# A conditioned transformer block on one core: first scale rows from products, heads permuted, stacking awaited by group and issued by SyncE alone, new order of work

### What is the reference?

```python
mod = jax.nn.swish(c) @ w_mod + b_mod
sh_msa, sc_msa, g_msa, sh_mlp, sc_mlp, g_mlp = jnp.split(mod, 6, axis=1)
xn = _ln(x) * (1 + sc_msa[:, None, :]) + sh_msa[:, None, :]
qkv = xn @ w_qkv + b_qkv
q, k, v = ...                       # (B, NH, N, HD) each
q = _ln(q, g_q)
k = _ln(k, g_k)
attn = jax.nn.softmax(jnp.einsum('bhqd,bhkd->bhqk', q, k) * HD ** (-0.5), axis=-1)
o = jnp.einsum('bhqk,bhkd->bhqd', attn, v)
o = o.transpose(0, 2, 1, 3).reshape(B, N, H) @ w_proj + b_proj
x = x + g_msa[:, None, :] * o
xn2 = _ln(x) * (1 + sc_mlp[:, None, :]) + sh_mlp[:, None, :]
h = jax.nn.gelu(xn2 @ w1 + b1, approximate=True)
x = x + g_mlp[:, None, :] * (h @ w2 + b2)
```

### Which lines change?

- The scale and shift rows of sequence 1 too are made by a product with a broadcast left side (`first_scale(1)`); all rows are stored to the scratch at once, later.
- The columns of q and k in the weights are permuted on the host, so that units 0 to 2, 3 to 5 and 6 to 7 lie in blocks 0, 1 and 2 of `qkT`, each filled by 6 DMAs.
- SP issues all 18 stacking DMAs, block by block, each block with its own semaphore; the scores wait for block 0 before unit 0, for block 1 before unit 3, for block 2 before unit 6.
- The order of work on TensorE, ScalarE, VectorE and SP is changed: the square sums and norms of q and k of sequence 1 move ahead of the loop, the splits of w1 and w2 move back (w1 into the loop at p = 0), the w2 load goes behind the first stacking, the layer norm scaling of p + 3 moves ahead of the output normalisation, a down product moves behind the next sequence's first scores.
- `qkT` is filled with its constants by ScalarE, not by GpSimd; weight tails have semaphores of their own.

```diff
-        def stack_rows(engine, s_done, r, q_part, k_part):
-            for h in range(BLOCK_HEADS):
-                at = HALF * (h % 2) + HD * r
+        def stack_rows(engine, s_done, k, r, q_part, k_part):
+            for j in range(2):
+                h, at = 2 * k + j, HALF * j + HD * r
...
+        def scored_before(n, k):
+            return UNITS * (n - 1) + min(BLOCKS * (k + 1), UNITS) if n else 0
...
             def stack(n):
                 sp.wait_ge(s_qkl, BLOCKS * n + BLOCKS)
-                sp.wait_ge(s_score, UNITS * n)
-                stack_rows(sp, s_stk, 2, Q_HI, K_LO)
-                stack_rows(sp, s_stk, 1, Q_LO, K_HI)
+                for k in range(BLOCKS):
+                    sp.wait_ge(s_score, scored_before(n, k))
+                    stack_rows(sp, s_stk[k], k, 2, Q_HI, K_LO)
+                    stack_rows(sp, s_stk[k], k, 1, Q_LO, K_HI)
+                    stack_rows(sp, s_stk[k], k, 0, Q_HI, K_HI)
...
-            sp.wait_ge(s_rows, 2)
-            sp.dma_start(mod_scratch[:, 0:2, :], mod_rows[:, 0:2, :]).then_inc(s_stored, 16)
-            sp.wait_ge(s_stored, 16)
-            load_scale(0, 1)
-            load_x(2)
-            sp.wait_ge(s_rows, 4)
-            sp.wait_ge(s_gb2, 1)
-            sp.dma_start(mod_scratch[:, 2:ROWS, :], mod_rows[:, 2:ROWS, :]).then_inc(s_stored, 16)
-            sp.wait_ge(s_stored, 32)
+            sp.wait_ge(s_rows, 6)
+            sp.wait_ge(s_gb2, 1)
+            sp.dma_start(mod_scratch[:, :, :], mod_rows[:, :, :]).then_inc(s_stored, 16)
+            sp.wait_ge(s_stored, 16)
             load_scale(0, 2)
             load_x(3)
             stack(0)
...
# GpSimd: stack_high(n) and its 6 DMAs per sequence are gone
-                if p + 1 < SEQS:
-                    stack_high(p + 1)
...
# TensorE
             def scores(p, u):
+                if u % BLOCKS == 0 and u:
+                    pe.wait_ge(s_stk[u // BLOCKS], STACKED * (p + 1))
...
-            for kind in range(2):
-                last = mod_product(psum[:, 4 + kind, 0:H], lambda k, rows: silu[0:rows, k, 0:1].broadcast_to((rows, P)), kind)
-            last.then_inc(s_bcmm, 1)
+            for n in range(2):
+                for kind in range(2):
+                    last = mod_product(psum[:, 4 + 2 * n + kind, 0:H],
+                                       lambda k, rows: silu[0:rows, k, n:n + 1].broadcast_to((rows, P)), kind)
+                last.then_inc(s_bcmm, 1)
...
-                pe.wait_ge(s_stk, STACKED * (p + 1))
-                pe.wait_ge(s_stkh, STACKED_HIGH * (p + 1))
+                pe.wait_ge(s_stk[0], STACKED * (p + 1))
...
# ScalarE, in the loop: w1 is rounded at p = 0, after the exponentials
+                if p == 0:
+                    round_weights("w1")
+                    round_tail("w1")
...
# VectorE, ahead of the loop and in it
+            qk_variance(1)
+            qk_rsqrt(1)
+            for t in range(TILES):
+                qk_normalise(1, t)
...
                 attn_read(p, 2)
+                if norm:
+                    ln_scale(0, p + 3)
                 attn_read(p, 3)
+                if norm:
+                    ln_shift(0, p + 3)
...
                 o_low(p)
                 if p == 0:
-                    dve.wait_ge(s_w2hi, 1)
-                    nc.vector.tensor_tensor(w2_lo[:, :, :], raw_w2[:, :, :], w2_hi[:, :, :], ALU.subtract).then_inc(s_w2, 1)
-                if norm:
-                    ln_scale(0, p + 3)
-                    ln_shift(0, p + 3)
+                    split_weights("w1")
```

More of the change, by code:

```diff
@@ L72, in dit_block @@
         w2_lo = sb("w2_lo", [P, FT, H], F32R)
-        with nc.sbuf_tensor("raw_mod", [KM + 1, 3, NMOD], F32) as raw_mod:
+        with nc.sbuf_tensor("raw_tail", [STACK, W_ALL], F32) as raw_tail:
             pass
@@ L78, in dit_block @@
         hid_lo = sb("hid_lo", [P, 2, 2 * SEQ], F32R)
+        with nc.sbuf_tensor("mod_rows", [SEQS, ROWS, H], F32) as mod_rows:
+            pass
         x2 = [sb(f"x2_{i}", [P, TILES, H]) for i in range(2)]
@@ L81, in dit_block @@
         y = sb("y", [P, TILES, H])
-        with nc.sbuf_tensor("raw_tail", [STACK, W_ALL], F32) as raw_tail:
+        with nc.sbuf_tensor("raw_mod", [KM + 1, 3, NMOD], F32) as raw_mod:
             pass
+        prob = sb("prob", [P, 4, 4 * SEQ])
         attn = sb("attn", [P, GROUPS, SEQ])
@@ L146, in qkv_bank, with ln_bank, qk_bank @@
             return 0 if n < 2 and t == 1 else 6
+        def ln_bank(which, n):
+            return 6 if which else 0 if n == 2 else 2
+        def qk_bank(n, i):
+            return 4 if n == 0 and i == 2 else QK_BANK + i % 2
         s_ident0, s_ident, s_const = sem("identity_zeroed"), sem("identity_ready"), sem("constants_made")
@@ L153, in dit_block @@
         s_raw = {n: sem(f"{n}_loaded") for n in ("qkv", "proj", "w1")}
+        s_rawt = {n: sem(f"{n}_tail_loaded") for n in ("qkv", "proj", "w1")}
         s_w2raw = sem("w2_loaded")
-        s_tail0 = sem("bias_rows_zeroed")
         s_sums, s_means, s_centred = sem("col_sums_done"), sem("col_means_done"), sem("w_qkv_centred")
@@ L179, in dit_block @@
         s_qsum, s_qvar, s_newton, s_qkn = sem("square_sums_done"), sem("qk_variance"), sem("newton_step"), sem("qk_normalised")
-        s_qkT, s_qkh, s_qkl, s_stk, s_stkh = (sem(n) for n in ("qk_transposed", "qk_high", "qk_low", "qk_low_stacked", "qk_high_stacked"))
+        s_qkT, s_qkh, s_qkl = sem("qk_transposed"), sem("qk_high"), sem("qk_low")
+        s_stk = [sem(f"qk_stacked_{k}") for k in range(BLOCKS)]
         s_score, s_exp = sem("scores_done"), sem("exp_done")
@@ L194, in dit_block @@
         weight_cols = {"qkv": slice(W_QKV, W_QKV + 3 * H), "proj": slice(W_PROJ, W_PROJ + H), "w1": slice(W_1, W_1 + MLP)}
-        low = slice(2 * TAIL, STACK)
+        low = slice(2 * TAIL, STACK - 1)
         def unit_tiles(i):
@@ L252, in load_weights @@
                 for rows in (slice(0, TAIL3), slice(TAIL3, STACK)):
-                    sp.dma_start(raw_tail[rows, c], w_tails[rows, c]).then_inc(s_raw[n], 16)
+                    sp.dma_start(raw_tail[rows, c], w_tails[rows, c]).then_inc(s_rawt[n], 16)
             def load_mod(cols, s_done):
@@ L299, in _ @@
                         for k in range(BLOCKS):
-                            units = range(k, UNITS, BLOCKS)
-                            sp.dma_start(qkT[at_row:at_row + 1, k, 0, 0:len(units), :].bitcast(F32),
-                                         shiftT[UNITS * j + k:UNITS * j + UNITS:BLOCKS, :]).then_inc(s_md, 16)
+                            units = min(BLOCKS, UNITS - BLOCKS * k)
+                            first = UNITS * j + BLOCKS * k
+                            sp.dma_start(qkT[at_row:at_row + 1, k, 0, 0:units, :].bitcast(F32),
+                                         shiftT[first:first + units, :]).then_inc(s_md, 16)
                 if p >= 2:
@@ L330, in _ @@
             last.then_inc(s_vz, 1)
[L331 to L334, removed]
+            pool.wait_ge(s_vz, 1)
             nc.gpsimd.memset(qk_parts[HALF:BROWS, :, BLOCKS - 1, :].bitcast(F32), 0.0).then_inc(s_qkz, 1)
@@ L410, in qk_transpose @@
                         col = c * H + b * BROWS
-                        last = nc.tensor.transpose(psum[0:rows, QK_BANK + i % 2, at * SEQ + t * P:at * SEQ + (t + 1) * P],
+                        last = nc.tensor.transpose(psum[0:rows, qk_bank(n, i), at * SEQ + t * P:at * SEQ + (t + 1) * P],
                                                    qk_norm[n % 2][:, t, col:col + rows], ident[:, :])
@@ L422, in scores @@
                         last = nc.tensor.matmul(psum[:, two + j, kt * SEQ:(kt + 1) * SEQ],
-                                                qkT[rows, u % BLOCKS, 1, u // BLOCKS, kt * P:(kt + 1) * P], qkT[rows, u % BLOCKS, 0, u // BLOCKS, :],
+                                                qkT[rows, u // BLOCKS, 1, u % BLOCKS, kt * P:(kt + 1) * P], qkT[rows, u // BLOCKS, 0, u % BLOCKS, :],
                                                 start=True, stop=True)
@@ L494, in _ @@
             ln_transpose(0, 0)
+            pe.wait_ge(s_w["qkv"], 1)
+            pe.wait_ge(s_scale[0], 32)
+            for half in range(2):
+                qkv(0, 0, half)
+            pe.wait_ge(s_rows, 2)
+            for half in range(2):
+                qkv(0, 1, half)
+            ln_transpose(0, 1)
             pe.wait_ge(s_mod2, 32)
-            pe.wait_ge(s_rows, 2)
             for kind in range(2, 4):
@@ L499, in _ @@
             last.then_inc(s_rowmm, 1)
[L500 to L504, removed]
+            pe.wait_ge(s_v, 1)
+            for half in range(2):
+                qkv(1, 0, half)
+            pe.wait_ge(s_rows, 4)
             for kind in range(4, 6):
@@ L507, in _ @@
             last.then_inc(s_rowmm, 1)
[L508 to L520, removed]
+            qk_transpose(0, 0)
+            qk_transpose(0, 1)
+            pe.wait_ge(s_rows, 6)
+            qk_transpose(0, 2)
+            pe.wait_ge(s_v, 2)
```

(115 more changed lines are left out.)

81 lines of the change are left out of this document (33 added, 48 removed).

### What does the profiler show before the change?

How to read it: one execution, slowest core, us unless ns; L and a number is a source line. 1 busy time by engine, 2 the same in 40 slices (tenths; PEclk the granted TensorE clock), 3 DMA queues, 4 the chain that set the end, 5 groups by cost and what they waited for, 6 DMA issues and landing times.

```text
span 393.1 us, 6446 instructions
## 1 busy us (share of the span) xinstructions
PE 311.1 (79%) x2392; PEld 252.7 (64%) x2392; DVE 231.6 (59%) x553; ACT 201.5 (51%) x344; POOL 43.0 (11%) x80
## 2 busy tenths in 40 slices
PE   1886631595529999999889998998999889979995
PEld 0444521364415689678858885887689668838995
DVE  6654348424961387658754776588547667525632
ACT  1245161356115565755674577457654756664431
POOL 7000030003000030003000300130012003000000
PEclk9969675589556999999999999999999999999999
DMA  7992125601351045304520451045105514610010
GB/s 203 228 303 63 39 57 141 199 1 31 124 150 52 2 108 161 103 33 137 145 90 30 133 164 46 31 136 160 47 12 142 153 37 104 190 48 2 1 47 30
DMA packets 22363, 38.13 MB, mean 97 GB/s; under 512 B 4056, under 2 KB 14786, under 8 KB 22328
## 3 DMA queue, kind: packets, MB, share of 16 engines
q1 hardware_dynamic: 20024, 32.36, 28.5%
q0 software_dynamic: 2304, 5.31, 5.2%
HBM read 19.31 MB, written 2.42 MB: 55 GB/s over the span
## 4 chain that ended last, share of the span: by engine, by line
PE 45%; ACT 14%; issue 12%; SPq 10%; DVE 10%; DMA 8%; DVEq 0%; ACTq 0%
PE psum L379 20%; SPq L207 9%; PE psum L481 9%; PE psum L434 7%; ACT prob L687 6%; DMA mod_scratch<-mod_rows 3%; PE psum L422 3%; DMA qkT<-qk_parts 3%; PE psum L411 2%; ACT L635 2%; PE psum L445 2%; DVE hid_lo L925 2%; DMA raw_mod<-in_b_mod 2%; DVE z_qkv L816 1%; PE psum L365 1%
## 5 line engine op out<-in xcount | busy, mean ns | idle before, releaser
L687 ACT ACTIVATE prob<-psum 128x1024 f32<-128x1024 f32 x64 | 62.0, 1023 | 33.3 <-PE psum L422 23.8
L422 PE MATMUL psum<-qkT 55*128 55x256 f32 x256 | 29.7, 337 | 28.0 <-DMA qkT<-qk_parts 18.8
L481 PE MATMUL psum<-w_hi,hid_hi 128*128 128x288 f32 x144 | 44.8, 311 | 4.9 <-DVE hid_lo L925 4.9
L422 PEld LDWEIGHTS psum<-qkT 55*128 55x128 f32 x256 | 19.8, 203 | 43.2 <-issue 30.0
L885 DVE COPY attn<-psum 128x256 f32<-128x256 f32 x32 | 13.6, 424 | 54.7 <-PE psum L434 54.7
L481 PE MATMUL psum<-w_hi,hid_lo 128*128 128x288 f32 x144 | 42.5, 295 | 0.0
L481 PE MATMUL psum<-w_lo,hid_hi 128*128 128x288 f32 x144 | 42.3, 294 | 0.0
L434 PE MATMUL psum<-prob,v_ext 128*32 128x256 f32 x512 | 36.0, 401 | 5.0 <-ACT prob L687 4.8
L703 ACT ACTIVATE hidden<-psum 128x512 f32<-128x512 f32 (+1 forms) x40 | 21.8, 546 | 30.5 <-PE psum L379 30.5
L925 DVE TENSOR_TENSOR hid_lo<-hidden,hid_hi 128x512 fp32r<-128x512 f32 (+1 forms) x40 | 25.4, 636 | 20.2 <-ACT hid_hi L703 19.4
L207 POOL DMA_DIRECT2D qkT<-qk_parts x48 | 24.2, 512 | 114.6 <-ACT qk_parts L681 114.6
(11 more groups left out here) (137 smaller groups left out, 653.7 us busy)
## 6 DMA issues: line engine op xcount, KB each, us to landing
qkT<-qk_parts SPq DMA_DIRECT2D x96, 108.0 KB
qkT<-qk_parts POOLq DMA_DIRECT2D x48, 108.0 KB, 2.8
x_ln<-in_x SPq DMA_DIRECT2D x8, 288.0 KB, 4.1
gate<-mod_scratch SPq DMA_DIRECT2D x16, 144.0 KB, 3.7
x_res<-in_x SPq DMA_DIRECT2D x8, 288.0 KB, 4.3
scale_rows_mlp<-mod_scratch SPq DMA_DIRECT2D x8, 288.0 KB, 4.6
out<-y SPq DMA_DIRECT2D x8, 288.0 KB, 2.2
scale_rows_qkv<-mod_scratch SPq DMA_DIRECT2D x7, 288.0 KB, 3.8
```

The lines of the kernel that those rows point to most:

```text
L422: last = nc.tensor.matmul(psum[:, two + j, kt * SEQ:(kt + 1) * SEQ], qkT[rows, u % BLOCKS, 1, u // BLOCKS, kt * P:(kt + 1) * P], qkT[rows, ...
L481: last = nc.tensor.matmul(psum[:, t, 0:H], a[:, i % 2, tok], w[:, f, :], start=(f == 0 and n == 0), stop=(f == FT - 1 and n == 2))
L687: nc.scalar.activation(prob[:, u % 4, :].rearrange("p (c n) -> p c n", c=2), psum[:, score_bank(u):score_bank(u) + 2, :], ACT.Exp).then_in ...
```

### How long did it take before?

| what | value |
|---|---|
| time, median of 3 runs (lowest to highest) | 396.07 us (393.73 to 398.13) |
| profiled execution: its own time / its span | 394.93 us / 393.1 us |
| TensorE matmul busy | 311.1 us, 79% of the span |
| VectorE busy | 231.6 us, 59% |
| ScalarE busy | 201.5 us, 51% |
| GpSimd busy | 43.0 us, 11% |
| granted TensorE clock, mean | 0.911 |
| granted clock, 43 to 74 us / 74 to 118 us / 157 to 310 us | 0.61 / 0.69 / 1.00 |
| TensorE busy in 43 to 74 us / 74 to 118 us / 196 to 235 us | 12.01 of 31 / 26.78 of 44 / 36.05 of 39 us |

### Did it help?

The edit saved 7.9% of the run time.

The changed kernel took 364.68 us (median of 4, 364.08 to 365.78) against 396.38 us of the kernel before on the same chip: ratio 0.9209, 95% interval 0.9151 to 0.9266, 31.7 us less. The profiled span went from 393.1 to 364.0 us. Some executions of a kernel run at a lower mean granted clock and over 1.5% longer than its fastest; ratios and intervals leave these out.

A forecast was written before the change was run, and what follows sets the result against it. It took TensorE to bound the kernel from about 120 us on, and chains through DMAs the head and sequence 0 to 1. Sum: 396 - 12 (head) - 8 (sequence 0 to 1) - 4 (later sequences) = 372 us, between 361 and 384.

The forecast's parts named there:

- Head: Start of the kernel up to the first score of sequence 0: first score near 60 us, 12 us less.
- the 13.1 us store of the first rows: In the head: the store holding layer norm 1 for 13.1 us leaves the path, as sequence 1 gets rows from products.
- q and k of sequence 0 end at 46 to 48 instead of 56 us: In the head: despite six more products and a later store, q and k of sequence 0 end at 46 to 48 us.
- the 13 us from there to the first score: In the head, from the end of q and k: six issues instead of twelve, 13 us where it took 16.
- Sequence 0 to 1: Passage between these sequences: earlier norm 8 us and six issues 5 us less, some 5 us taken back: 8 less.
- It added 5 us: Sequence 0 to 1: six stacking issues now suffice, 5 us less.
- the 5 us that it subtracted: Sequence 0 to 1: rounding w1 early, and units 3 and 6 waiting 5 and 10 us, take some 5 us back.
- Later sequences: After sequence 0 to 1: remaining stacking waits give some 3 us, the new order 1 or 2; 4 in the sum.
- The way to the other side: Each sequence: unit 6 waits for SyncE's eighteen issues, some 4.7 us times 8, about 405 us; doubted, slower given 0.03.

### Why was the prediction right, and where it was not?

The prediction was 372 us, 361 to 384; the kernel took 364.68 us instead of 396.38. Side and range were right, the size a quarter too small: 24 forecast, 31.7 measured.

**Main cause.** The first scores of a sequence no longer wait for the whole stacking (the 18 DMAs that bring the pieces of q and k into `qkT`), and the new order of work removes many short waits around them. TensorE's waits of all kinds fell from 77.5 to 50.5 us, 27.0 of the 29.1 us by which the profiled span fell; those for the stacking fell from 18.8 to 1.6. Two runs in the new order of work, on one chip, differ in these waits alone: awaited by blocks the kernel took 365.6 us, awaited whole 389.6 us in one execution and 396.1 to 396.5 in three, where the kernel before took 395.1. So without the waits by block hardly any gain is left. With SyncE issuing all 18 DMAs and all 18 awaited it took 424.5 us in its one execution, and TensorE waited 52.0 us for the stacking. The order of work has its own part: with the kernel before changed in its stacking alone, by blocks, it took 382.1 us, ratio 0.9644, some 14 to 16 us less; the new order and the rest added 13 us by the spans (377.0 to 364.0), 17 by the ratios.

**Head: 12 us forecast, 9.7 measured, with a wrong reason.** The prediction said that the 13.1 us store of the first rows leaves the path of norm 1 (the layer norm of sequence 1, which needs these rows) because a product replaces it. In the changed kernel with the store put back alone, it took 361.0 us, ratio 0.9165, no more than the changed one, and the first score came at 58.6 us where the same chip had 61.0 and 61.3 with the product: the six extra products cost some 2.5 us and bought nothing. The store was on the path in the old order, in which the chain goes from it through norm 1 and the products of sequence 1 to the transposes of sequence 0. In the new order TensorE asks for norm 1 only after the products of sequence 0, at 33.6 us, and with the store put back norm 1 was ready at 33.5, just in time; q and k of sequence 0 ended at 47.0 us, not at 56.0 as before. So the order of work took the store off the path. Whether the product alone would have done so in the old order was not run.

The term that q and k of sequence 0 end at 46 to 48 instead of 56 us was too good, they ended at 49.6; the 13 us from there to the first score were right, 12.8. The earlier end of q and k hardly shows in the first score, since SyncE stores rows and issues loads first and begins the stacking only at 53.4 us. The kernel before with the stacking by blocks alone began it at 54.5 and had its first score at 62.7 us; the changed kernel had it at 62.5, the kernel before at 72.2. Waiting for one block alone is therefore enough for the head's gain; the new order with the stacking awaited whole had the first score at 68.6.

**Sequence 0 to 1: 8 us forecast, 9.3 measured, for the main reason given.** The prediction said that SyncE is no longer held back by the layer norm of a later sequence, 8 us, and this came: from the first score of sequence 0 to the start of stacking of sequence 1 it took 32.1 us before and 22.7 after. It added 5 us because six issues suffice for the first block where twelve were awaited. They were there too, since block 0 landed 5.2 us before the first score of sequence 1, but ahead of that score TensorE waited 5.9 us for norm 2 (the layer norm ahead of the MLP) instead, behind 4 us of the w1 split on VectorE. So the 5 us that it subtracted were right in size and only in part for the reason given: the work on w1 took them, by its split and not by its rounding, and the waits of units 3 and 6 of sequence 0, which the prediction counted in, did not occur; their blocks landed 1.6 and 1.9 us before them. Stacking by blocks alone in the old order made 5.1 us of the gain, and putting the layer norm of p + 3 back to its late place in the new one cost 4.5.

**Later sequences: 4 us forecast, 10.1 measured. This is the term that was mis-sized.** The prediction saw TensorE busy for 36 of 39 us, took the 3 us that the stacking's wait still held, and gave the new order 1 or 2. The order gave most of it: with stacking by blocks alone the middle sequences kept their 38.0 us, and with the order they take 36.4. Two parts were undone singly in the changed kernel: the old order of scores, products and values cost 0.5 us a sequence, the late layer norm of p + 3 0.7. By the total times these two cost some 7 and 8 us, by the spans 3.8 and 4.2. The waits for exponentials (13.9 us in all) and for the split of the hidden layer (4.9) were in the profile before, each under 1 us and so easy to pass over; after, they are 3.7 and 0.3. About 9 us of others came in their place: for the low part of norm 2 5.1 us, where none stood before, and for `attn` 4.4, where it was 0.5. The remaining 0.4 us or so of a sequence was not isolated.

**The way to the other side was real, and the change avoids it.** The prediction feared that 18 issues of SyncE, landing after 17 us, would be waited for in each sequence, for about 405 us (its own 4.7 us times 8 on top of 372 gives 410). With all 18 awaited at the first score the kernel took 424.5 us: TensorE waited five to seven us at each later sequence, near what was worked out, and then got half a clock. In one sequence the granted clock was 0.50 (1.2 GHz) for 5.8 us after 6.4 us without work, and 18 products took 4.6 us for 2.6. The Trainium skill, page "TensorE: Matmul & The Clock Gate", section "HAM oscillation — how this bites in real kernels", describes this: waits for DMAs between bursts of matmuls let the clock be throttled, so each next burst starts cold. The trace agrees. By blocks, block 0 of sequences 1 to 7 landed 4.7 to 5.8 us before its first score, and block 2 3.7 to 7.5 us before unit 6, which is what makes SyncE alone possible.

**SyncE alone is neither gain nor loss.** With six of each 18 DMAs given back to GpSimd, still awaited by block, the kernel took 365.6 us, ratio 0.9256 against 0.9209, intervals overlapping. The Trainium skill, page "DMA: Bandwidth & Descriptors", section "Issuing engines are not separate DMA queues", says that issuing from several engines saves only the time on the sequencer, usually small beside the DMA. That it saves no more the runs bear out; that this time is small they do not: 18 issues took 15.3 us, the last landing some 3 us after. It is small only in its effect, once nothing waits for all of them.

### What carries over to other kernels?

Ask of a batch of small DMAs which of them the next instruction needs, lay the data out so that the first few suffice, and wait for those alone; where that removes a wait before a burst of matmuls it can save the clock too. Do not count a long DMA as removed from the path until you have asked when its reader would otherwise have come: one that hides behind products can cost less than the instructions that replace it, and a mere change of order may hide it. And a busy share of 93% in a loop leaves a gain in its many waits of half a microsecond: add them up by releaser before you call the stage bound.

### What did the runs show that was not expected?

- SyncE's issues slow down beside GpSimd's. Alone, in the changed kernel, an issue of 108 KB took 0.79 us (median) and 1.3 at most; with GpSimd issuing at the same time, or just before, single ones took up to 2.9 us, and twelve took 12.1 to 14.0 us in the loop for 9.9. The kernel before shows both: for sequences 1 to 4 the late norm held SyncE back until GpSimd had issued, and twelve took 9.9 to 10.8 us; for sequences 5 to 7 the two issued together, and twelve took 12.5 to 13.4. So six issues more on SyncE, 15.3 us for 18, cost some 2 us over sharing, not the 4.7 us of six issues. Why they slow down was not tested.
- Undoing one part of a change and doing it alone gave different answers: the stacking by blocks was worth 14 to 16 us in the old order and 24 to 31 us in the new one.
